# Statistics kept as columns, W in halves, channel sums in batches of four, small rows loaded at the head

## What was changed

- Channel sums: PE takes 24 groups in six batches of four, DVE takes 8. The ring has six slots, the two new ones in `work`, and a slot is free only when the batch that holds its group is done. The last batch runs ahead of the last Gram group.
- The biases and gamma are loaded as three rows on one partition, issued by ACT ahead of all else; five small products behind the first batch turn them into columns.
- Statistics are columns (two values for each partition, `KB` = 2). A matrix `gavg`, which averages blocks of 8 partitions, gives group means by a product with two columns. Where a row is needed, PE multiplies a column, read 128 times, by the identity (`row_from_column`).
- W is made in two halves, and PE begins with the first. W is turned on PE (`w_turned`), and the output's statistics come out of one product of W with Sc and two columns beside it.
- In `CHAIN` there are 26 early pairs and 38 late ones. The E steps are placed otherwise: one more ahead of the covariance (`h0`), one more in `crop`, one more in `casm`, one less in `w1`. The S step of `rank` moves to `w1`.
- On DVE the start of the first root product (`T0m`) stands ahead of the S steps of `casm`.

```diff
-DVE_SUMS = (2, 5, 8, 11, 14, 15, 18, 19, 22, 23, 26, 27)
+DVE_SUMS = (4, 5, 10, 11, 16, 17, 22, 23)
+BATCH = 4
+PE_BATCHES = [PE_SUMS[i:i + BATCH] for i in range(0, len(PE_SUMS), BATCH)]
+RELEASED = [max([b[-1] for b in PE_BATCHES if g in b] + [g]) + 1 for g in range(GROUPS)]
+SLOTS = 6
...
-CHAIN = [("sums", "SS", GRAM_BANKS), ("asm", "RRRRRR", GRAM_BANKS), ("rank", "RRS", GRAM_BANKS),
+CHAIN = [("sums", "SS", GRAM_BANKS), ("asm", "R", GRAM_BANKS), ("mid", "RR", GRAM_BANKS), ("exp", "R", GRAM_BANKS),
+         ("rank", "RRR", GRAM_BANKS), ("W", "R", GRAM_BANKS),
...
 # SP
-                if i == 7:
-                    sp.dma_start(b1c[:, :], b1.rearrange("(k p) -> p k", p=P),
-                                 allow_slow_non_contiguous=True).then_inc(small_in, 16)
...
 # ACT
+            act.dma_start(small_row[:, 0:C], b1.rearrange("(a n) -> a n", a=1)).then_inc(small_in, 16)
+            act.dma_start(small_row[:, C:2 * C], b2.rearrange("(a n) -> a n", a=1)).then_inc(small_in, 16)
+            act.dma_start(small_row[:, 2 * C:2 * C + 1], gamma.rearrange("(a n) -> a n", a=1)).then_inc(small_in, 16)
...
 # DVE, behind the last group
             fill("sums")
+            dve.wait_ge(e["psum_done"], 1)
+            link(tt(accd[:, 0:C], accd[:, 0:C], ROW[:, 0:C], ALU.add))
+            tt(accd[:, 0:C], accd[:, 0:C], ROW[:, C:2 * C], ALU.add).then_inc(e["fold_d"], 1)
...
+            dve.wait_ge(e["mean"], 1)
+            stt(out=nshcol[:, :], in0=mcol, scalar=float(N), in1=mom[:, 0, :], op0=ALU.mult, op1=ALU.subtract)
+            link(tt(sqm[:, :], mcol, mcol, ALU.mult))
+            dve.wait_ge(e["sq_ps"], 1)
+            stt(out=vecol[:, :], in0=sq_ps, scalar=EPS, in1=sqm[:, :], op0=ALU.add, op1=ALU.subtract).then_inc(e["ve"], 1)
...
+            dve.wait_ge(e["gr0"], 1)
+            for k in range(KB):
+                dve.wait_ge(e["den"], k + 1)
+                link(v.reciprocal(rden[:, k:k + 1], den[:, k:k + 1]))
+                link(tt(acol[:, k:k + 1], gr0col[:, k:k + 1], rden[:, k:k + 1], ALU.mult))
+                stt(out=Wm[:, k, :], in0=V[:, k, :], scalar=acol[:, k:k + 1], in1=dgW[:, k, :],
+                           op0=ALU.mult, op1=ALU.add).then_inc(e["W"], 1)
...
+            dve.wait_ge(e["w_turned"], 1)
+            link(cp(w_turned[:, :, :], w_turned_ps))
+            for m in range(KB):
+                dve.wait_ge(e["WS"], m + 1)
+                cp(mean_sum_sq[:, m, 0:2], halves[m][:, C:C + 2])
+                last = v.tensor_tensor_reduce(out=Q[:, m, :], in0=halves[m][:, 0:C], in1=w_turned[:, m, :], scale=1.0, scalar=0.0,
+                                              op0=ALU.mult, op1=ALU.add, accum_out=mean_sum_sq[:, m, 2:3])
+            last.then_inc(e["ymom"], 1)
...
 # PE
+                if gr == GROUPS - 2:
+                    pe.wait_ge(l_done, GROUPS)
+                    channel_sums(PE_BATCHES[-1]).then_inc(e["psum_done"], 1)
...
+            for m in range(KB):
+                last = mm(sums_ps[:, m:m + 1], accd[:, m * P:(m + 1) * P], onesf[:, 0:1], start=True, stop=True)
+            last.then_inc(e["sums"], 1)
+            fill("asm")
+            pe.wait_ge(e["scol"], 1)
+            mm(mean_ps, gavg, mom[:, 0, :], start=True, stop=True).then_inc(e["mean_ps"], 1)
...
+            row_from_column(alphacol, "alphacol", COL[:, C:2 * C], "alpha")
+            row_from_column(betacol, "betacol", G0[:, 0:C], "beta_ps")
```

More of the change, by code:

```diff
@@ L283, in part, with slot_of, wait_for_slot @@
             return xs[:, :, :].bitcast(f16)[:, :, (2 * a + k) * P:(2 * a + k + 1) * P]
+        def slot_of(g):
+            return g - KEPT[-1] - 1 if g > KEPT[-1] else g % SLOTS
         def half_of(g):
-            return keep[:, g - KEPT[0]] if g in KEPT else hl[:, g % HL]
-        def ring_before(g):
-            return g - HL - KEEP if g >= KEPT[-1] else g - HL
+            if g in KEPT:
+                return keep[:, g - KEPT[0]]
+            s = slot_of(g)
+            return hl[:, s] if s < HL else more[:, s - HL]
+        def wait_for_slot(eng, g):
+            before = [b for b in range(min(g, KEPT[0])) if slot_of(b) == slot_of(g)]
+            if g not in KEPT and before:
+                eng.wait_ge(gram_read, RELEASED[before[-1]])
         def unit_of(words, w0, n):
@@ L457, in _ @@
                     last.then_inc(g32_act, 1)
-                if f"c{i}" in STEPS:
+                if i == 8:
+                    for j in range(FREED_FIRST, KEEP):
+                        act.wait_ge(turned_kept[j], 16)
+                    fill("h0")
+                if i >= 8:
                     fill(f"c{i}")
@@ L679, in _ @@
+            tt(c0col[:, :], ycol, mcol, ALU.add)
             dve.wait_ge(e["r1"], 1)
             tt(nb1[:, :], r1col[:, :], bzcol[:, :], ALU.mult).then_inc(e["nb1"], 1)
-            stt(out=groups(bz_row[:, :]), in0=groups(ROW[:, 0:C]), scalar=-1.0, in1=spread(ymean), op0=ALU.mult, op1=ALU.subtract)
-            link(tt(c0[:, :], ymean, mean, ALU.add))
             dve.wait_ge(r_done, len(RING_PAIRS))
@@ L891, in matvec @@
                 return last
-            def row_of(ps, lhs, rhs):
-                for k in range(KB):
-                    last = mm(ps, lhs(k), rhs(k), start=(k == 0), stop=(k == KB - 1))
-                return last
             def transposed_pieces(names):
@@ L978, in _ @@
[L978 removed]
             pe.wait_ge(e["Sc"], 1)
[L980 to L983 removed]
+            unused_products(X0[:, 0:C], 10)
+            pe.wait_ge(e["mstat"], 1)
+            for k in range(KB):
+                pe.wait_ge(e["W"], k + 1)
+                for m in range(KB):
+                    last = nc.tensor.transpose(w_turned_ps[:, m, k * P:(k + 1) * P], Wm[:, k, m * P:(m + 1) * P], ident)
+                if k == KB - 1:
+                    last.then_inc(e["w_turned"], 1)
+                for m in range(KB):
+                    last = mm(halves[m][:, 0:C + 2], Wm[:, k, m * P:(m + 1) * P], Sc_v[:, k, :], start=(k == 0), stop=(k == KB - 1))
+                    if k == KB - 1:
+                        last.then_inc(e["WS"], 1)
```

323 lines of the change are left out of this document (143 added, 180 removed).

## What the kernel has to compute

```
x = x + _L0_conv_ref(_gn(x), gamma)          # group norm, then a channel attention
x = x + _L1_conv_ref(_gn(x), w1, b1, w2, b2) # group norm, then a gate from a covariance root

_gn: 32 groups of 8 channels, mean and variance over (H, W, 8)
_L0: p = channels x 16384 pixels; s = p p^T; m = softmax(s); out = gamma * (m^T p) + p
_L1: cov of the middle 48 x 48 pixels (read as channels x 2304), divided by its trace;
     5 Newton-Schulz steps for its root; mean of each row -> w1 -> relu -> w2 -> sigmoid; y * x
```

## Where the time went without the edit

| | us |
|---|---|
| median of 3 runs (lowest, highest) | 218.15 (217.69, 218.79) |
| profiled execution, its own time | 218.26 |
| its span on the slowest core, core 3 | 216.4 |
| spans of all cores | 213.8 to 216.4 |
| PE, DVE, ACT, POOL busy | 197.7, 162.4, 94.0, 35.5 |

### Profiler output for the unedited kernel

How to read it: one execution, slowest core, us unless ns; L and a number is a source line. 1 busy time by engine, 2 the same in 40 slices (tenths; PEclk the granted TensorE clock), 3 DMA queues, 4 the chain that set the end, 5 groups by cost and what they waited for, 6 DMA issues and landing times.

```text
span 216.4 us, 3695 instructions; the slowest of 8 cores (213.8 to 216.4 us)
## 1 busy us (share of the span) xinstructions
PE 197.7 (91%) x1486; PEld 141.2 (65%) x1486; DVE 162.4 (75%) x278; ACT 94.0 (43%) x128; POOL 35.5 (16%) x44
## 2 busy tenths in 40 slices
PE   2898979799999859899999699999999999999994
PEld 2444434344445747454469588899988888888883
DVE  4569867999997994799885565476299999855553
ACT  3445635567625575298834777675440000000000
POOL 2000000000000102100000000000069999910000
PEclk9999999999999996999999999999999999999999
DMA  7999599999999999163889299999916899999955
GB/s 179 281 301 335 190 324 330 312 321 333 228 177 192 186 204 196 32 91 72 162 159 167 43 174 208 179 106 224 204 36 265 323 371 345 348 346 339 354 229 197
DMA packets 67505, 49.01 MB, mean 226 GB/s; under 512 B 60064, under 2 KB 60576, under 8 KB 65824
## 3 DMA queue, kind: packets, MB, share of 16 engines
q1 hardware_dynamic: 65472, 42.48, 80.3%
q10 hardware_dynamic: 2016, 6.29, 8.2%
HBM read 17.30 MB, written 16.78 MB: 157 GB/s over the span
## 4 chain that ended last, share of the span: by engine, by line
PE 54%; DVE 7%; ACT 3%; issue 1%; POOL 0%; DVEq 0%; ACTq 0%
PE TP L867 15%; PE G L867 8%; PE ROW L867 7%; PE X L867 4%; PE G L881 3%; PE MAT L867 2%; PE X L881 2%; PE COL L889 2%; PE G L1005 2%; PE G L1006 1%; ACT parts L450 1%; PE X L996 1%; PE ROW L895 1%; PE MAT L881 1%; PE ROW L1014 1%
## 5 line engine op out<-in xcount | busy, mean ns | idle before, releaser
L951 PE MATMUL G<-parts 128*128 128x512 f16 x92 | 35.9, 391 | 2.6 <-DVE parts L585 2.6
L585 DVE TENSOR_TENSOR parts<-xs,parts 128x1024 f16<-128x1024 f32 x24 | 28.5, 1221 | 9.9 <-ACT parts L401 9.8
L526 DVE TENSOR_TENSOR kept<-xs,kept 128x1024 f16<-128x1024 f32 x20 | 24.2, 1223 | 13.0 <-ACT kept L401 13.0
L401 ACT ACTIVATE parts<-xs 128x1024 f16<-128x1024 f32 x24 | 24.4, 1051 | 21.7 <-DMA xs<-in_x 21.7
L401 ACT ACTIVATE kept<-xs 128x1024 f16<-128x1024 f32 x28 | 28.8, 1051 | 9.7 <-DMA xs<-kept 4.9
L952 PE MATMUL G<-parts 128*128 128x384 f16 x92 | 30.7, 334 | 0.0
L951 PEld LDWEIGHTS G<-parts 128*128 128x128 f16 x92 | 9.1, 99 | 17.9 <-DVE parts L585 5.5
L867 PE MATMUL TP<-wsp,xs 128*128 128x256 f16 x168 | 20.3, 272 | 0.0
L395 POOL TENSOR_TENSOR xs<-xs,rest 128x512 f32<-128x512 f32 x12 | 15.6, 1304 | 27.6 <-DVE rest L810 27.6
L867 PE MATMUL G<-wf,xs 128*128 128x256 f16 x168 | 19.5, 273 | 0.0
L867 PEld LDWEIGHTS TP<-wsp,xs 128*128 128x128 f16 x168 | 16.4, 100 | 2.7 <-issue 0.4
(11 more groups left out here) (235 smaller groups left out, 327.8 us busy)
## 6 DMA issues: line engine op xcount, KB each, us to landing
xs<-in_x SPq DMA_DIRECT2D x13, 1024.0 KB, 22.2
out<-xs SPq DMA_DIRECT2D x19, 512.0 KB, 6.4
out<-xs ACTq DMA_DIRECT2D x10, 512.0 KB, 8.6
xs<-in_x SPq DMA_DIRECT2D x6, 512.0 KB, 8.5
out<-xs ACTq DMA_DIRECT2D x4, 256.0 KB, 2.4
out<-xs SPq DMA_DIRECT2D x2, 256.0 KB, 2.2
xs<-kept SPq DMA_TRANSPOSE x28, 4.9
kept<-in_L_conv_w SPq DMA_DIRECT2D x16, 16.0 KB, 1.9
```

The source lines that it names most:

```text
L401: copy = lambda o, i: nc.scalar.activation(o, i, ACT.Copy)
L526: tt(at[:, :, C:2 * C], xs[:, t0:t0 + AG, :], at[:, :, 0:C], ALU.subtract).then_inc(sl_done, 1)
L585: tt(half_of(gr)[:, :, C:2 * C], x_g, half_of(gr)[:, :, 0:C], ALU.subtract).then_inc(l_done, 1)
L951: mm(G0[:, :], h[:, 0:P], h, **io[t])
```

## Timing with the edit

The kernel now needs 4.5% less time.

The changed kernel takes 208.18 us, the median of 4 runs (207.27 to 208.84), against 217.92 for the kernel before (217.35 to 218.79, 4 runs). The ratio is 0.955, 95% interval 0.950 to 0.960. The profiled execution took 208.19 us; its longest span is 205.9 us, on core 0. Every ratio compares executions in which both halves of the chip ran alike; of each kernel of the second group of experiments there are at most three such executions, and of two of them one or none, so there the medians given are of all executions and the stages say more than the times.

The account below looks back on a forecast made before the run. PE work and waits were taken to bound the kernel, with DVE the path in the chain. Terms -2.0 - 7.7 - 0.4 - 2.0 + 0.45 + 0.5 = -11.15 gave span 205.3, time 207.0 us, range 205.0 to 210.2.

Parts of the forecast that it names:

- Load, -2.0: Load up to the Gram matrix's end: fewer PE waits, less 0.5 us for small products; -2.0, between -1.0 and -2.6.
- the dip: Near 23 us in the load, transfers slow while three small transfers are worked off; taken as 2.3 us of loss.
- Chain, -7.7: Gram matrix's end to the second norm's shift `nb1`: shorter by 7.9 us, 0.2 of it lost to crop units.
- Front, W and back: Parts of the chain: pieces to `nmx` 6.35 us, exponential and W 2.55, then to `nb1`, forecast to end at 80.9.
- `nb1` to the root: Between second norm's shift and first root product: wait ahead of covariance -0.4, wait ahead of root -2.0; two more early pairs.
- Root to the last add: Behind the root: two late pairs fewer at 1.31 us each, one E fewer in `w1`, beta's row +0.45.
- Tail, +0.5: End of the kernel: last stores land 0.5 us later, since the write-out is 2.6 us shorter with the same bytes.
- The free 3.7 us: Transfers over 202 to 214 us fill 0.69 of the time, so 3.7 us are free and 1.1 stay free.
- The rival of the stores: At the end: stores become the bound through two more early pairs; 2.0 us later than forecast, 209.0; chance 0.12.
- the rival's mechanism: Between 66.6 and 69.8 us: PE's clock falls in new gaps, work takes up to twice as long; +2.0, 209.0; chance 0.18.
- The hand-overs: In the chain: some twelve small steps between engines, each 0.25 us dearer than taken; +3, 210.0; chance 0.12.
- the rival of the load: In the load: it gives nothing back, the dip being another's doing or the ring stalling PE; 209.0; chance 0.05.

Follow-up runs that it names:

- second group of experiments: Four kernels, each the changed kernel with one part undone, on a slower chip where the kernel before took 221.79 us.
- b_rows: Kernel before with biases and gamma loaded as three rows at the head, turned into columns by five small products; 218.07 us, ratio 1.003.
- a_oldsmall: Changed kernel with the old small loads, 4-byte pieces behind the eighth load of x, no rows or small products; 209.74 us, ratio 0.965.
- a_lastbatch: Changed kernel with the last batch of PE's channel sums two groups earlier; 207.19 us, ratio 0.953.
- a_srank: Changed kernel with the S step back in the chain behind W, one S fewer in w1; median 219.15 us.
- b_warm: Kernel before with 32 unused products ahead of W in place of 12; 217.24 us, ratio 1.000.
- a_early24: Changed kernel with 24 early pairs in place of 26, one of h0 and one of crop made late; 206.89 us, ratio 0.952.
- a_whole: Changed kernel with W made in whole, DVE and PE waiting for both halves; 209.20 us, ratio 0.963.
- a_nofill: Changed kernel without the ten unused products ahead of W; 212.67 us, ratio 0.962.

## Afterwards

### Why the prediction was right, and where it was not

Predicted were 207.0 us, in a range of 205.0 to 210.2; measured are 208.18, and 207.30 on another chip. Its terms:

- **Load, -2.0: mis-sized.** It gave 0.86 in the mean and 1.35 on core 3. The waits went about as forecast, from 4.3 to 2.1 us on core 3 and from 4.0 to 2.2 in the mean. The term that failed is that of the five small products: taken at 0.5 us, they took 1.2, near the upper bound that the same sentence gives for them. So the dip did cost PE waits, and the edit that removed it cost nearly as much again, which is why b_rows and a_oldsmall move the Gram matrix by only 0.2 to 0.3. Where the dip's loss stays in full is in the last two S steps, 1.3 us of chain in a_oldsmall. Which other part gives the 0.86 isn't shown.
- **Chain, -7.7: right in its steps, wrong at its start.** `nb1` was to end at 80.9; it ended at 80.17 on core 3. Front, W and back were forecast at 6.35, 2.55 and 4.45 us; from the first copy of a piece at 66.50 they are 6.6, 2.5 and 4.5. The start was forecast at 67.55 and said to be DVE's to set. It is 66.50: ACT's copies for the last two S steps, forecast at 63.3, began at 60.28, so DVE was done early enough to wait 1.90 us for PE, and a_lastbatch shows that PE sets the start. The products of two columns cost 0.34 to 0.39 a pair, not 0.28; what that adds is within the error of the other steps, and the estimate of 0.7 us for four of them, worked out from a figure for a single 16-bit product, was further off. The S step was counted as 1.23 us of DVE; its own row had a wait of 3.11 in front, and a_srank puts its move at 4.7 in the new order. The sum came out since the new sequence was built from its operations, without that step. To work the gain out as the sum of the edits would have failed: clock and S step overlapped (b_rows, b_warm), and the sizes that the runs give, 1.3 for these two, 1.55 for the reductions, 4.7 for the S step and 1.4 for the halves, come to more than the 8.3 gained. No run undoes the columns ahead of W; that they shortened the front from 9.5 to 6.6 us rests on the rows alone.
- **`nb1` to the root: as forecast.** One pair for 0.4 of wait, a second pair, and a third for the 2.0 us wait of the root: +0.9 + 1.3 + 1.3 - 2.0 = +1.5; measured +1.5.
- **Root to the last add: as forecast.** One pair fewer in `w1`, two late pairs fewer, +0.45 for beta: -3.5; measured -3.56.
- **Tail, +0.5: right in the mean, not on the slowest core**, where it was +1.94, 1.4 over the forecast. On that core the last add came 0.8 earlier than forecast, so the span is 205.9 for 205.3. Another 0.4 of the miss is the time around the span, 2.3 us for the 1.9 taken over from the kernel before. The free 3.7 us were taken from a mean share of 0.69 over 12 us; in the changed kernel the share is 0.99 from 190 to 197 us, so they aren't free there. That this makes the long tail is supported by a_early24, not shown. The rival of the stores described it, at about two thirds of its price. The sign of being wrong that was named for it, a last store over 3 us after the last add, came true, but the kernel before had tails over 3 us as well, so it tells little.
- **The other rivals.** From 66 to 70 us the clock stayed at 1.00 and PE was busy throughout, with no gap that the trace records. Where PE did wait, 1.65 us on core 6 of a_oldsmall and 2.0 us in a_whole, it fell on some cores; behind the 1.73 us of a_nofill and the 0.63 us ahead of W it fell on none. So the rival's mechanism is real, and its condition was not met. The forecast's argument against it, that waits of 1.4 us in the load left the clock whole, holds for the core that it was read from; on core 2 of b_rows the clock was half behind a wait of 1.36. The hand-overs were no dearer than taken. The dip was the small loads' doing (b_rows), so the rival of the load was not met either, though the load gave less than half of its forecast in the mean.

The Trainium skill, page "TensorE: Matmul & The Clock Gate", section "HAM oscillation — how this bites in real kernels", says that a kernel whose work comes in short bursts with waits between them pays for the fall of the clock again at each burst; these traces agree in kind, with products of 1.07 in place of 0.60 behind a single wait of 2.01 us on three of eight cores of a_whole.

### What to carry over

When a serial chain is shortened, build the new one from its operations, and look in the old rows at the waits in front of each step, not at its duration: a step of 1.23 us that stands behind another engine's queue cost 4.7 when it was put back. Two delays beside each other hide each other, so a test that removes one of them and shows nothing doesn't clear it: look in its trace whether the wait has gone. An edit's own cost can hide its gain in the same way, as five small products of 1.2 us did with the 1.25 us of waits that they saved. Read the free time of the transfers from short stretches next to the end, not from a mean.

### What the runs showed of the hardware

- Half clock came behind a wait of PE of 2.65 us ahead of W on five of eight cores (six in b_rows; with b_warm's fillers on none), behind 2.01 us there on three of eight (a_whole), and behind 1.73 us there on none (a_nofill). In other places it came behind 4.97 us on all cores (a_srank), behind 1.95, 1.65 and 1.36 us on one core each (b_warm, a_oldsmall, b_rows), and behind the 1.85 us ahead of the root in the kernel before on none. So the length of the wait alone doesn't tell. The products behind such a wait took about 1.8 times as long.
- One chip granted 0.81 to 0.94 of the clock from 30 to 60 us of the load to a PE that was busy all that time (a_nofill, all cores), where the changed kernel had 1.00 on its chip. On a third chip cores 4 and 5 of b_rows had 0.95 in that stretch.
- In each of the 14 profiles one core of a pair got its first load 1 to 3 us after the other (ACT's first copy at 4.2 to 4.9 against 5.7 to 7.4 us), in both kernels. Which one it is changes between executions.
- 384 pieces of 4 bytes beside the loads took the transfers to 0.50 to 0.88 of their time over 5 us, and the copies that wait for the transposes queued behind the loads came 3.6 us later for it (b_rows and the kernel before, in the mean).
- All twelve tails over 4 us in the 14 profiles are on cores 0, 2, 4 and 6. In the longest of the changed kernel's first profile the last transfers have a share of 0.06 for a microsecond, as much as one of sixteen DMA engines would give.
